# A language-model tower on one core: the first gelu of the expert stage stays in its PSUM bank, and GpSimd rounds the sums with a copy in a written-out loop

**Profiler page.** The page is one execution under the profiler, slowest core; times in us unless marked ns, Lnnn a source line. Parts: engine busy times, 40 slices in busy tenths (PEclk is TensorE's granted clock), DMA queues, the critical chain, the costliest instruction groups (busy, mean ns, idle before and its releaser), DMA issues.

```text
span 1171.4 us, 19566 instructions
## 1 busy us (share of the span) xinstructions
PE 1063.1 (91%) x5408; PEld 747.9 (64%) x5408; DVE 940.0 (80%) x2428; ACT 724.1 (62%) x1280; POOL 704.3 (60%) x961
## 2 busy tenths in 40 slices
PE   5989888698999899888999898999999999999997
PEld 3766655576667766776667665666666666666664
DVE  2788789788657875678657852999999999999997
ACT  2333545465566555655566554777878778777786
POOL 7632266776237542666147523679777777777755
PEclk9999999799999999999999999999999999999999
DMA  5100000000000010001000000000000000000000
GB/s 165 34 1 0 1 0 19 1 0 12 25 19 1 0 37 2 17 0 35 1 19 1 1 1 0 1 1 10 1 9 0 9 9 0 9 0 9 0 10 9
DMA packets 9329, 13.74 MB, mean 12 GB/s; under 512 B 1344, under 2 KB 6848, under 8 KB 9152
## 3 DMA queue, kind: packets, MB, share of 16 engines
q1 hardware_dynamic: 8256, 11.08, 3.0%
q0 software_dynamic: 1024, 2.10, 0.6%
HBM read 11.08 MB, written 2.10 MB: 11 GB/s over the span
## 4 chain that ended last, share of the span: by engine, by line
PE 33%; DVE 32%; issue 20%; POOL 8%; ACT 4%; DVEq 1%; POOLq 1%; DMA 0%; ACTq 0%
DVE hT L999 7%; DVE kT L1018 6%; PE ps L1336 5%; DVE qT L1018 5%; PE ps L264 4%; PE ps L1553 3%; POOL cm L459 2%; POOL rstd L321 2%; ACT pr L1224 2%; PE ps L1386 2%; PE ps L1427 2%; PE ps L1306 2%; PE ps L1307 2%; PE ps L1308 2%; DVE st L619 2%
## 5 line engine op out<-in xcount | busy, mean ns | idle before, releaser
L1223 ACT ACTIVATE pr<-ps,c_moe 128x512 f32<-128x512 f32 x256 | 176.1, 688 | 91.1 <-DVE hT L999 89.3
L1224 ACT ACTIVATE pr<-hT,c_moe 128x512 f32<-128x512 f32 x256 | 182.8, 714 | 0.0
L999 DVE TENSOR_TENSOR hT<-ps,rb 128x512 f32<-128x512 f32 x256 | 173.4, 678 | 2.6 <-PE ps L1518 2.3
L1336 PE MATMUL ps<-g,w_f 128*128 128x512 f32 x320 | 164.9, 597 | 0.0
L1516 PE MATMUL ps<-x_hi,w_up_hi 128*128 (+1 forms) x256 | 157.8, 616 | 1.6 <-issue 1.6
L1108 ACT ACTIVATE g<-ps,w_f 128x512 f32<-128x512 f32 x160 | 108.2, 688 | 63.8 <-PE ps L1308 63.6
L1018 DVE TENSOR_TENSOR qT<-pr 128x512 f32<-128x512 f32 x128 | 134.7, 1052 | 4.2 <-ACT pr L1224 3.4
L320 POOL TENSOR_TENSOR st_ve<-st_var,eps_t 128x4 f32<-128x4 f32 x80 | 16.4, 206 | 199.4 <-DVE st_var L631 199.3
L459 POOL TENSOR_TENSOR cm<-cm 128x136 f32<-128x136 f32 x192 | 90.7, 472 | 64.9 <-DVE cm L864 51.4
L1018 DVE TENSOR_TENSOR kT<-pr 128x512 f32<-128x512 f32 x128 | 123.9, 968 | 4.5 <-ACT pr L1224 3.4
L1306 PE MATMUL ps<-x_hi,w_hi 128*128 128x512 f32 x160 | 103.0, 644 | 12.1 <-DVE x_lo L650 12.1
(11 more groups left out here) (164 smaller groups left out, 2644.4 us busy)
## 6 DMA issues: line engine op xcount, KB each, us to landing
w_f<-ffn_w SPq DMA_DIRECT2D x5, 515.5 KB, 3.2
w_up<-moe_up SPq DMA_DIRECT2D x4, 512.0 KB, 3.6
out<-h_tok SPq DMA_DIRECT2D x8, 256.0 KB, 2.3
w_down<-moe_down SPq DMA_DIRECT2D x1, 1280.0 KB, 10.8
w_la<-attn_w SPq DMA_DIRECT2D x4, 257.0 KB, 2.7
w_dn<-moe_dn SPq DMA_DIRECT2D x4, 192.0 KB, 4.0
x<-emb,idx POOLq DMA_INDIRECT x32, 2.5
pos_sb<-pos SPq DMA_DIRECT2D x1, 256.0 KB, 2.7
```

Of the source, the lines that this page charges most:

```text
L999: dve.tensor_tensor(z2[u % 2][:, :], bank(MZB[u % 4]), rb[:, turn(b)], ALU.mult).then_inc(mz2_ready, 1)
L1223: act.activation(g1[u % 2][:, :], bank(MZB[u % 4]), ACT.Gelu, bias=b1)
L1224: act.activation(g2[u % 2][:, :], z2[u % 2][:, :], ACT.Gelu, bias=b1).then_inc(mg_ready, 1)
L1336: ins = pe.matmul(bank(YB[s]), w_f[:, FF + j * P:FF + (j + 1) * P], g[u % 4][:, :], start=(j == 0), stop=(j == J - 1))
```

**Starting point.**

| | value |
|---|---|
| time, median of 3 runs | 1172.63 us |
| span of the profiled execution | 1171.4 us |
| first gelu (L1223), starts of the first and the last of 256 | 734.1 us, 1162.3 us |
| TensorE busy in 880 to 960 us | 77.66 of 80 us |
| VectorE busy in 880 to 960 us | 78.43 of 80 us |
| ScalarE busy in 880 to 960 us | 63.98 of 80 us |
| GpSimd busy in 880 to 960 us | 62.97 of 80 us |
| granted TensorE clock in 880 to 960 us | 1.00 |

**Task.**

```python
# x: (8, 512, 128); E = 8 experts, dff = 512, K = 2
probs = softmax(x @ Wg)
top_p, _ = top_k(probs, 2)
top_p = top_p / sum(top_p, axis=-1)
out = 0
for i in range(2):
    w_in = x * top_p[..., i:i + 1]
    h = gelu(einsum('btd,edf->ebtf', w_in, W1) + b1)
    out = out + einsum('ebtf,efd->btd', h, W2) + sum(b2)
```

**Patch.** The first gelu is written back into the PSUM bank that it reads, and the sum on VectorE reads it from that bank and the second gelu from SBUF. On GpSimd, the rounding of the sum is a copy instead of a multiplication by one, and the loop over batches 1 to 6 is written out in the program; the loops of the other engines are left as they are.

```diff
-        g1 = [pr[0][0], pr[0][1]]
         g2 = [pr[1][0], pr[1][1]]
...
                 src = hid[SPLIT[i] % 4][:, :]
-                pool.tensor_tensor(hid_hi[HB[i]][:, :], src, one_t[:, 0:1].broadcast_to([P, S]), ALU.mult
-                                   ).then_inc(hid_hi_ready, 1)
+                pool.tensor_copy(hid_hi[HB[i]][:, :], src).then_inc(hid_hi_ready, 1)
                 pool.wait_ge(hid_hi_ready, at + 1)
...
             experts(0, first=True)
-            with pool.Fori(1, B - 1) as b:
+            for b in range(1, B - 1):
                 experts(b)
             experts(B - 1, last=True)
...
                     dve.wait_ge(mg_ready, b * (E * J) + (u + 1))
-                    dve.tensor_tensor(hid[u % 4][:, :], g1[u % 2][:, :], g2[u % 2][:, :], ALU.add).then_inc(mh_ready, 1)
+                    dve.tensor_tensor(hid[u % 4][:, :], bank(MZB[u % 4]), g2[u % 2][:, :], ALU.add).then_inc(mh_ready, 1)
...
                     act.wait_ge(mz2_ready, b * (E * J) + (u + 1))
                     b1 = c_moe[:, E + u:E + u + 1]
-                    act.activation(g1[u % 2][:, :], bank(MZB[u % 4]), ACT.Gelu, bias=b1)
+                    z = bank(MZB[u % 4])
+                    act.activation(z, z, ACT.Gelu, bias=b1)
                     act.activation(g2[u % 2][:, :], z2[u % 2][:, :], ACT.Gelu, bias=b1).then_inc(mg_ready, 1)
```

**Outcome.** The kernel after takes 1146.49 us (median of 4 runs, 1144.83 to 1146.67), the kernel before 1172.14 us (median of 4 runs, 1169.72 to 1172.99).

What follows compares the result with a forecast made beforehand. TensorE was to bound the expert stage after VectorE: 53.5 us per batch to 50.8 allowed 22 us in all; with about 0.5 us per batch kept by boundaries and waits, 17 to 18 remained, giving 1155 us, range 1149 to 1165.

Steps and rivals of the forecast that it cites:

- The sum shortens to about 680 ns: VectorE's sum of the two gelus, expert stage: 680 ns expected for 969 to 1047, about 0.33 us less per unit, 10.6 us per batch.
- The change adds no wait: Expert stage: TensorE already waits for a unit's sum before overwriting its bank, and the gelu already follows the multiply reading it.
- ScalarE has room: Expert stage, before the change: ScalarE is busy for 63.98 of 80 us.
- TensorE then sets the pace: Expert stage: VectorE stops being the limit and TensorE's undelayed work takes 50.8 us per batch, allowing 2.7 us less per batch.
- eight equal batches: Expert stage: one batch before taken as 428.2/8 = 53.5 us; 2.7 us allowed per batch, 22 us in all.
- 50.8 us of TensorE work per batch: Ups 22.4, split downs 8.4, whole downs 17.2, transposes or ratio products 1.8, logits 1.0 us.
- The reserve: About 0.5 us per batch kept by batch boundaries and a few waits for GpSimd's splits, leaving 17 to 18 us of gain.
- The copy and the written-out loop count as nothing: GpSimd: its copy for the rounding and its written-out loop were given no effect on the time.
- The strongest way to the other side: GpSimd copy much slower, or written-out code stalls, so TensorE waits for splits: near 1185 us; chance of slower 0.04.

**Why the direction was right and the size too small.**

The cause of the 25.65 us: VectorE's sum of the two gelus read two SBUF tiles and stood still whenever a GpSimd operation on a full 128x512 tile, mostly a split, had begun before it: 191 of the 256 sums took over 0.75 us, and each of them ended 0.54 to 0.56 us after such an operation. With that VectorE set the pace of the expert stage. With one input in PSUM the sum is not held up; it fell from 969 to 1047 ns on average to 687 ns, and TensorE's own work became the limit. Writing the gelu back to its bank alone took 1146.48 us, as fast as the whole change. Cutting GpSimd's splits to 8 columns with both inputs of the sum left in SBUF took 1147.89 us, with sums of 688 to 740 ns.

- The sum shortens to about 680 ns, some 0.33 us per unit: right. It took 687 ns, 0.28 to 0.36 us less.
- The change adds no wait, since TensorE and ScalarE already wait for what the bank needs, and ScalarE has room: right. TensorE is busy for 79.7 to 79.8 of 80 us, and its matmuls waited for other engines for 2.6 us in all in the stage, for 15.9 before. ScalarE's gelu into PSUM takes 661 ns for 688 into SBUF. The page ScalarE: Activation LUTs of the Trainium skill, section Step-by-step: what each stage is for, calls PSUM the lower-latency destination; the trace agrees, by 27 ns of 688.
- TensorE then sets the pace: right. Taking 22.1 us of TensorE passes away made the kernel after 21.0 us faster, and left the kernel before as it was (ratio 0.9992, 0.9978 to 1.0005).
- TensorE's time was charged to eight equal batches, and this is the step that failed. The prediction counted 50.8 us of TensorE work per batch and kept 0.5 us back for boundaries and for waits on GpSimd's splits, 51.3 in all. Eight times that is 410.4 us from the first start of the first gelu to its last, where 403.5 were measured. In the middle batches the charge was right: each of six took 51.3 us. The ends of the stage are shorter. From the first gelu of the first batch to that of the second are 48.8 us (18 whole and 11 split down products on TensorE, where a middle batch has 20 and 12), and from the first gelu of the last batch to the last gelu's start 46.9 us (no logits, no ratio products, 31 of 32 first products). These are 2.5 and 4.4 us less than was charged, together 6.9, and 410.4 - 6.9 = 403.5. The time before was an average over all eight, 428.2 / 8 = 53.5 us, with its short ends in it (53.0 and 50.5 us, where a middle batch took 54.2), so full batches were taken from an average one: 2.2 us per batch, where five of the six middle batches gained 2.9, the first batch 4.2 and the last 3.6.
- That the middle batches came out at 51.3 us is in part luck. TensorE is busy for 51.1 of it. Its work was about 0.3 us more than counted (transposes and ratio products are 3 x 0.44 + 0.89 = 2.2 us for 1.8, the whole down products 17.5 for 17.2, the logits 0.8 for 1.0, the first products 22.3 for 22.4), and it was idle for 0.2 us, not 0.5. The reserve was too large by what the work was too small.
- With this the gain adds up. The prediction's 428.2 - 410.4 = 17.8 us and the 6.9 make 24.7, and the starts of the first gelu show 428.2 - 403.5 = 24.7. The profiled execution also reached the stage 1.2 us sooner (732.9 us for 734.1) and was 0.6 us shorter behind its last start. The change touches nothing ahead of the stage, and in the six kernels of the experiments the stage began anywhere from 732.1 to 734.6 us, so this is taken for scatter.
- The copy and the written-out loop count as nothing: right in this kernel, where the time is 1146.49 us with them and 1146.48 without. It isn't so in the kernel before. The same copy and loop with both gelus in SBUF took 1212.48 us, 40 us more than before, though the rounding fell from 1040 to 611 ns; the loop written out alone took 1171.57 us (ratio 0.9991, 0.9979 to 1.0002). The rounding then ended before the next sum was ready, the subtraction began 0.02 us ahead of that sum, and the sum stood still for all of it: 1.84 us.
- The strongest way to the other side was a slow copy or a stall in the written-out code. Neither came: the copy takes 611 ns. What could have made the change slower was the opposite, a faster GpSimd operation next to a sum that still had two SBUF inputs.

**What to carry to other kernels.**

Where a VectorE operation with two SBUF inputs has durations from 0.67 to 1.7 us for one shape, lay the GpSimd operations beside it before anything else: here each of the 191 sums over 0.75 us ended 0.54 to 0.56 us after the GpSimd operation that had begun first. Take one of its inputs from PSUM rather than shorten the GpSimd operation, since a shorter one can shift the order and block more. When the limit moves to an engine that runs ahead of the others, take that engine's pieces from the chain of waits as the new time, and size the first, a middle and the last batch each on its own, before and after: here a middle batch gained 2.9 us, the first 4.2 and the last 3.6.

**What the runs showed of the hardware.**

- A GpSimd operation that became 0.43 us shorter made a kernel 40 us slower, through the order in which it and VectorE began.
- At 128x512, GpSimd's rounding takes 611 ns as a copy and 1040 ns as a multiplication with a broadcast column; the subtraction of two full tiles takes 1300 ns when VectorE does not hold it up.
- The multiply and the sum on VectorE take 678 to 687 ns on average with one PSUM and one SBUF input, whether or not GpSimd runs, and the sum takes 674 ns at its fastest with both in SBUF: at this size the place of the input mattered through GpSimd, and otherwise by less than 20 ns.
- GpSimd operations on 128x4, up to 1.5 us long, did not hold up a sum with two SBUF inputs: beside them the sum took 0.67 to 0.69 us. Each of the 191 long sums stood behind an operation on 128x512.
